# Gated attention block with a routed mixture of experts on eight cores: three products, and the rounding of the weights, moved in their order

**Trace summary.** The page is one execution under the profiler, slowest core; times in us unless marked ns, Lnnn a source line. Parts: engine busy times, 40 slices in busy tenths (PEclk is TensorE's granted clock), DMA queues, the critical chain, the costliest instruction groups (busy, mean ns, idle before and its releaser), DMA issues. The chain is left out here.

```text
span 175.7 us, 3668 instructions; the slowest of 8 cores (174.1 to 175.8 us)
## 1 busy us (share of the span) xinstructions
PE 164.4 (94%) x1340; PEld 134.8 (77%) x1340; DVE 138.5 (79%) x245; ACT 99.6 (57%) x197; POOL 83.2 (47%) x87
## 2 busy tenths in 40 slices
PE   7699998999999998999899999999999999999991
PEld 7578555655655675999798888888888888888891
DVE  5499999999899784776884788888888888884443
ACT  3458897989889876375455444444444444442210
POOL 5569999995659170100006445555554545450000
PEclk9999999999999999999999999999999999999999
DMA  4993686999942403000001433233300000000003
GB/s 109 182 276 106 111 291 169 343 268 301 346 167 52 130 2 90 4 0 2 4 0 35 144 93 90 90 90 90 93 0 0 0 0 6 2 0 0 0 0 119
DMA packets 10353, 16.71 MB, mean 95 GB/s; under 512 B 1504, under 2 KB 6880, under 8 KB 10336
## 3 DMA queue, kind: packets, MB, share of 16 engines
q1 hardware_dynamic: 9616, 15.97, 32.1%
q10 hardware_dynamic: 720, 0.53, 1.0%
HBM read 13.60 MB, written 0.52 MB: 80 GB/s over the span
## 5 line engine op out<-in xcount | busy, mean ns | idle before, releaser
L432 POOL TENSOR_TENSOR w_lo<-ws,w_hi 128x768 fp32r<-128x768 f32 x24 | 48.6, 2027 | 50.0 <-ACT w_hi L543 49.4
L968 PE MATMUL bank<-xh,w_hi 128*128 128x512 f32 (+1 forms) x120 | 42.6, 355 | 0.0
L646 DVE TENSOR_REDUCE mt<-bank 128x2 fp32r<-128x512 f32 x64 | 40.9, 682 | 2.0 <-PE bank L864 1.6
L968 PE MATMUL bank<-xl,w_hi 128*128 128x512 f32 (+1 forms) x120 | 41.9, 349 | 0.0
L968 PE MATMUL bank<-xh,w_lo 128*128 128x512 f32 (+1 forms) x120 | 41.7, 348 | 0.0
L769 DVE TENSOR_TENSOR hf<-su,wb 128x512 f32<-128x512 f32 (+1 forms) x30 | 38.8, 1296 | 0.1
L553 ACT ACTIVATE sl<-bank 128x512 f32<-128x512 f32 (+1 forms) x30 | 15.2, 511 | 40.5 <-PE bank L968 40.5
L522 ACT ACTIVATE pr<-bank 128x512 f32<-128x512 f32 x64 | 35.1, 598 | 4.2 <-PE bank L876 3.5
L761 DVE TENSOR_TENSOR su<-sl,bank 128x512 f32<-128x512 f32 (+1 forms) x30 | 17.3, 578 | 17.9 <-issue 9.1
L1008 PE MATMUL bank<-w_hi,ks 128*128 128x256 f32 x96 | 27.0, 281 | 0.7 <-DVE qs L753 0.7
L1008 PE MATMUL bank<-w_lo,ks 128*128 128x256 f32 x96 | 26.9, 281 | 0.0
(11 more groups left out here) (97 smaller groups left out, 214.5 us busy)
## 6 DMA issues: line engine op xcount, KB each, us to landing
ws<-in_w_all SPq DMA_DIRECT2D x24, 384.0 KB, 5.4
vals<-in_v_cols SPq DMA_DIRECT2D x3, 512.0 KB, 6.9
ks<-k_hi SPq DMA_DIRECT2D x6, 128.0 KB, 5.4
qs<-q_hi SPq DMA_DIRECT2D x6, 128.0 KB, 3.9
su<-in_qk_stack SPq DMA_DIRECT2D x4, 128.0 KB, 6.0
xin<-in_x_rows SPq DMA_DIRECT2D x4, 128.0 KB, 5.0
knat<-in_k_stack SPq DMA_DIRECT2D x3, 128.0 KB, 5.0
vals<-in_v_cols SPq DMA_DIRECT2D x1, 384.0 KB, 5.8
```

What stands on the lines that cost most here:

```text
L432: pool.tensor_tensor(w_lo[:, c % WEIGHT_RING, :], ws[:, c % STAGE_RING, :], f32(w_hi[:, c % WEIGHT_RING, :]), ALU.subtract).then_inc(w_lo_ ...
L646: dve.tensor_reduce(mt2[:, s % SCORE_RING, :, row], s_ps[(JOBS * s + j) % BANKS], AX_X, ALU.max, negate=True).then_inc(max_done, 1)
L968: last = pe.matmul(ps, w[:, r, col], x[:, k, tokens], start=(k == 0 and w is w_hi and x is xh), stop=(k == KT - 1 and w is w_lo))
```

**Old kernel.**

- time, median of 3 runs: 177.87 us (177.52 to 178.44)
- the profiled execution's own time, and its span: 178.59 us, 175.7 us
- spans of the cores: 174.1 to 175.8 us
- TensorE busy (matmul): 164.4 us, 94%
- VectorE, ScalarE, GpSimd busy: 138.5, 99.6, 83.2 us
- chain that ended last: PE L968 28%, PE L1008 19%, DVE 1%

**Reference program.**

```python
def reference(x, ctx, g_xattn, g_ffn, gamma, gate_w, w_gate, w_up, w_down):
    x = x + tanh(g_xattn[0]) * attention(layernorm(x), ctx, ctx, gamma)   # 8 heads of 8 channels, softmax over 256
    h = layernorm(x).reshape(-1, 256)
    logits = h @ gate_w.T                           # 32 experts
    w, e = top_k(logits, 8)
    masked = zeros.at[rows, e].set(softmax(w))      # tokens x experts
    g = einsum('th,eih->tei', h, w_gate)            # 32 experts x 96
    u = einsum('th,eih->tei', h, w_up)
    p = silu(g) * u * masked[:, :, None]
    return x + tanh(g_ffn[0]) * einsum('tei,ehi->th', p, w_down)
```

**Change tried.** The up half of unit 1 is issued ahead of the last `turn_results` (transposes of the last attention results) and ahead of `turn_weights(0)`. Whole chunk 6 is issued ahead of `down(0)`; after chunk 6 come `down(0)` and `down(1)`, after chunk 7 `down(2)` and `down(3)`, after chunk 8 `down(4)` and `down(5)`, and from chunk 9 on `down(c - 3)` as before. ScalarE rounds the weights of a chunk one unit later in its order.

```diff
+        OUTPUTS = {6: (0, 1), 7: (2, 3), 8: (4, 5)}
...
                 high_hidden(n)
-                if n - 2 in range(WEIGHT_RING, CHUNKS):
-                    if n - 2 == WEIGHT_RING:
+                if n - 3 in range(WEIGHT_RING, CHUNKS):
+                    if n - 3 == WEIGHT_RING:
                         act.wait_ge(w_hi_done, WEIGHT_RING)
-                    weights_hi(n - 2)
+                    weights_hi(n - 3)
...
             sums(STEPS - 1)
+            unit_up(1)
             turn_results(PAIRS - 1)
             turn_weights(0)
-            unit_up(1)
             turn_attended(TILES - 1)
...
-            for c in range(LAG):
-                down(c)
             for c in range(HALVES, CHUNKS):
                 whole_chunk(c)
-                down(c - LAG)
+                for before in OUTPUTS.get(c, (c - LAG,)):
+                    down(before)
             for c in range(CHUNKS - LAG, CHUNKS):
                 down(c)
```

**Estimate beforehand.** TensorE was taken to bound the kernel, with only its holes to save: -0.75 + 0.2 = -0.55 us, perhaps a little more on other cores, from 177.87 to 177.25 us, range 176.6 to 177.9.

**Effect.** Change in run time: -0.59%.

The kernel with the change takes 177.01 us (median; 178.13 us before, both in the same comparison). The ratio is 0.9941, with a 95% interval of 0.9918 to 0.9964, so it is 0.64 to 1.46 us faster, by the ratio 1.05 us. 177.25 us was forecast.

A forecast was written before the change was run, and what follows sets the result against it.

The forecast's parts named there:

- the one given 0.63: Whole kernel: the outcome that its time stays within 0.5% of before, given a chance of 0.63.
- TensorE bounds the kernel here and only its holes can be saved: From the units on: TensorE runs matmul after matmul; no product is added or removed, so only its waits can shrink.
- filling the wait for ScalarE's copy with the up half of unit 1: Before the last turn of attention results: 0.79 us of work in a 0.49 us wait, losing 0.15 to 0.3 us.
- closing the hole in front of the first output: Before the first output: chunk 6 starts at once in place of waiting for VectorE's low hidden part, gaining 0.75 us.
- other cores wait longer: Cores other than the profiled one: longer waits might bring perhaps a little more than the 0.55 us gain.
- the sum's 0.55: Whole kernel: the net gain of 0.55 us, from -0.75 us at the first output and +0.2 us at attention's end.
- the later rounding makes no new wait: Chunk 8 and later: low weights ready at some 96.3 us, 2 us early; in later chunks about 2.5 us early.
- the part behind chunk 9 is unchanged: The tail of the kernel: it was to stay unchanged, with no term in the sum.
- The strongest way to the other side: Chunk 8 onward: waits for low weights, a few tenths of a us each, some 179 us; chance of slower 0.06.
- The first term: Before the first output: the closed wait for VectorE, put at -0.75 us.
- the second right: At attention's end: the moved up half delays the chain to the turn of attended rows, put at +0.2 us.
- the third was put at nothing: The tail of the kernel: forecast as unchanged, so it adds nothing to the sum.

**Why the prediction came out right in its direction and too small in its sum.**

The time fell from 178.13 to 177.01 us. The main cause of the measured gain is the closed wait in front of the first output product. Before, TensorE was done with unit 11, the last of the half-chunk units, and stood there until VectorE had the low hidden part of unit 6, which the first output reads. With whole chunk 6 put ahead of the outputs, it goes on without a pause, and the outputs find their hidden parts ready. With this reordering alone (chunk 6 first, outputs two by two) the stretch from the end of unit 11 to chunk 9 fell from 17.92 to 16.86 us and the time to 0.9938 of before; with chunk 6 moved and nothing else, the stretch was 16.92 us.

The step that failed is the size of that wait: closing it was put at 0.75 us, and the stretch got shorter by 1.06 us. That the forecast time of 177.25 us still came within 0.24 us of the measured one is in part luck. It was counted from 177.87 us, the median of 3 runs, where the kernel before took 178.13 us in the comparison; the gain itself was forecast as 0.62 us and measured as 1.05 us. The measured 0.59% also lies in the outcome that was given the chance of 0.31 (faster by over 0.5%), not in the one given 0.63, though the interval, 0.36 to 0.82%, reaches into both.

Point by point:

- *That TensorE bounds the kernel here and only its holes can be saved* held. Between the last sums of attention and the end it had two waits before the change and one after it, and the sum of the stretches fell by 103.71 - 102.80 = 0.91 us, which lies in the measured 0.64 to 1.46 us. But 0.04 us of this fall came behind chunk 9, where there was no hole to close (see below).
- *That filling the wait for ScalarE's copy with the up half of unit 1 moves the wait and costs 0.15 to 0.3 us* held. The wait of 0.49 us went, one of 0.55 us came at the turn of the attended rows, and the stretch grew from 18.76 to 18.95 us. With the up half moved alone the kernel took 178.48 us against 178.15 us (ratio 1.0000 to 1.0052); with it put back in the new kernel the stretch was 18.74 us. What sets this stretch is a chain through three engines: sums (TensorE), copy (ScalarE), turn (TensorE), reciprocal and division (VectorE), turn (TensorE). The up half used to stand inside the chain, where it covered VectorE's part; ahead of the turn it delays the rest of the chain. From the sums to the first turn it took 1.57 us before (core 1) and 1.82 us after (core 5), from there to the turn of the attended rows 1.42 and 1.37 us: 0.25 us lost and 0.05 us won.
- *That closing the hole in front of the first output is worth 0.75 us* was the step that failed in size. These are the rows of the kernel before, core 1 (start and length in us):

```profile
86.69 0.28 PE L968 MATMUL bank<-xl,w_hi 128*128 128x256 f32 x1
86.81 0.28 PE L968 MATMUL bank<-xh,w_lo 128*128 128x256 f32 x1
87.84 0.36 PE L1008 MATMUL bank<-w_hi,ks 128*128 128x256 f32 x1 [0.75 <-DVE qs L753]
88.03 0.29 PE L1008 MATMUL bank<-w_hi,qs 128*128 128x256 f32 x1
88.16 0.28 PE L1008 MATMUL bank<-w_lo,ks 128*128 128x256 f32 x1
```

  The 0.75 us is the idle time of the third row, counted from the end of the product before, which the records put 0.28 us behind its start. But back-to-back products of 256 columns start 0.12 us apart, so what a wait costs is read from start to start: from 86.81 to 87.84 us is 1.03 us for a step of 0.12 us, a loss of 0.91 us. The first three outputs took 4.31 us and outputs 3, 4 and 5 1.42, 1.41 and 1.42 us, 8.56 us in all, where six outputs after the change take 3 x 2.82 = 8.46 us: 0.10 us more, about 0.07 of it in the 0.19 us from the first product behind the wait to the second. The forecast took these 4.31 us, 1.44 us an output, for their plain length. The last 0.04 us is chunk 7, 2.80 against 2.76 us. Together 1.05 us on this core.
- *That other cores wait longer*, for which the forecast took off another 0.07 us (0.62 us in place of the sum's 0.55), did not hold: core 1 has the longest wait in front of the first output, 0.75 us, and the others 0.72 to 0.74 us.
- The Trainium skill bears on the spacing of the products ("TensorE: Matmul & The Clock Gate"). Its section "Single matmul latency" has a single bf16 matmul of N columns, at full clock, last (398 + N)/2.4 ns. Its section "Back-to-back issue gap" has the isolated gap as N/2.4 + 2.5 ns, and 131 ns for 512 columns in a real stream of weight loads and matmuls. For 256 columns the two formulas are estimates of 272 and 109 ns. This trace, whose operands are not bf16, lies near both, with 0.28 us from start to modelled end and 0.12 us from start to start; but its products of 512 columns start 0.23 us apart, near the formula's 216 ns and not at 131 ns, and the measurement decides.
- *That the later rounding makes no new wait* held. Chunk 8 was forecast at 98.3 us, with its weights ready at 96.3; in the trace it starts at 98.51 us. GpSimd's row of 4.31 us holds two operations, for chunks 8 and 9: the first begins at 94.63 us and takes 1.99 us, so chunk 8's weights are ready at 96.62 us, and the second is done at 98.94 us, where chunk 9 starts at 104.09 us. TensorE waits for weights in none of the kernels with the outputs two by two: with the rounding left at its old place the sum of the stretches was 102.59 us, with it later 102.58 us (both with the up half at its old place).
- *That the part behind chunk 9 is unchanged* missed by 0.04 us. The rows of the kernel before (core 1) have the start of chunk 6, the output behind it, the start of chunk 7 and the output behind that:

```profile
92.15 0.40 PE L968 MATMUL bank<-xh,w_hi 128*128 128x512 f32 x1
...
94.91 0.28 PE L1008 MATMUL bank<-w_hi,ks 128*128 128x256 f32 x1
...
96.33 0.40 PE L968 MATMUL bank<-xh,w_hi 128*128 128x512 f32 x1
...
99.13 0.28 PE L1008 MATMUL bank<-w_hi,ks 128*128 128x256 f32 x1
```

  Chunk 6 takes 2.76 us and chunk 7 2.80 us, though both are 12 products of one shape. All six kernels have this on every core: where single outputs stand between the chunks, every second chunk takes 0.04 us more, from the second or third of them on at the latest. From chunk 9 on, each core had 8 such longer pieces before the change (the outputs at the end, with 5.57 in place of 5.52 us, are one of them where chunk 23 is not), and 7 after it, since chunks 6 to 10 all take 2.76 us there. One piece less is the 0.04 us. Among chunks 6 to 8 one or two were longer before and none after, which is the last 0.04 us in the point on the first output. What makes every second one longer was not tried.
- *The strongest way to the other side* was that the later rounding makes chunk 8 and those behind it wait for the low parts of their weights, because GpSimd and VectorE get in each other's way, for about 179 us. It did not come about, though the two do get in each other's way. The timeline of VectorE after the change has one kind of operation at two lengths, 0.68 and 2.28 us. The long one began 0.11 us behind an operation of GpSimd, which is shown under them from the timeline of that engine and ends at 103.86 us:

```profile
96.55 0.68 DVE L756 TENSOR_TENSOR qs<-hf,ks 128x512 fp32r<-128x512 f32 x1
...
102.13 2.28 DVE L756 TENSOR_TENSOR qs<-hf,ks 128x512 fp32r<-128x512 f32 x1
```

```profile
102.02 1.84 POOL L435 TENSOR_TENSOR w_lo<-ws,w_hi 128x768 fp32r<-128x768 f32 x1 [3.07 <-ACT w_hi L546]
```

  The short one, at 96.55 us, began 0.03 us ahead of the second operation in GpSimd's row of two, and there it was GpSimd that took longer, 2.36 us in place of 1.84. But VectorE had 2 us of slack per chunk here (its waits for silu before 101.53 and 107.11 us are 2.03 and 2.10 us), so TensorE waited for none of it. The Trainium skill ("SBUF — State Buffer", section "Who interferes with whom") has a VectorE instruction with two SBUF inputs contend with a GpSimd one that reads SBUF, the second to issue blocked until the first is done. The trace agrees: the long one ends at 104.41 us, 0.55 us behind GpSimd's end, near the 0.68 us that it takes alone.

The sum was thus -0.75 + 0.2 = -0.55 us where the traces give -1.06 + 0.19 - 0.04 = -0.91 us. The first term was too small, the second right, and the third was put at nothing. The measured 1.05 us can't be told from the 0.91 us. What stays open is why the first product behind the wait is 0.19 us ahead of the next in place of 0.12 us, and why every second chunk takes longer where single outputs stand between them.

**What to carry to other kernels.**

Where an engine runs back to back and bounds the kernel, read what a wait costs from start to start, against the spacing of its steady rows; the idle column of a pipelined engine leaves out part of it (0.75 us shown, 0.91 lost, 1.06 gained). Work put into a wait helps only if it doesn't delay the chain behind that wait and isn't what covered the next one: here it filled 0.49 us and cost 0.19 us. For the wait on the lagging VectorE the filler that served was work whose own inputs were long there, and longer (chunk 6, 2.76 us) than the 0.91 us that the wait cost; a shorter filler was not tried.

**What the runs showed beyond that.**

All cores take nearly the same time from the last sums of attention on: 103.63 to 103.78 us before, 102.77 to 102.84 us after. Yet the start of those sums is spread over 66.40 to 68.08 us before and 66.96 to 68.30 us after. The differences between cores arise ahead of the changed part. A difference of 0.2 us that no interval of times resolves showed in every core when the traces were cut at the same instructions, as the cores of one kernel agree there within 0.15 us.
